# Projecting edge keys and values beside a neighbour sum, and moving the last layer's one-hot matrices to ScalarE

### What is the reference?

```python
# layer 1
neigh_sum = segment_sum(h[src], dst)
h_NN = h.sum(0) - neigh_sum
x = x + normalise(h_NN) @ W.T + b
# layer 3: 8 heads of 16
q = (h @ Wq.T + bq).reshape(n, 8, 16)
k = (edge_attr_128 @ Wk.T + bk).reshape(e, 8, 16)       # one row for each edge
v = (edge_attr_128_n2 @ Wv.T + bv).reshape(e, 8, 16)
score = einsum('ehd,ehd->eh', q[src], k) * 0.25
m = segment_max(score, src)
ex = exp(score - m[src])
w = ex / (segment_sum(ex, src)[src] + 1e-16)
x = x + segment_sum(v * w[..., None], src).reshape(n, 128) @ Wo.T + bo
```

### Which lines change?

`sum_edges` gets the raw edge keys and values and the two weights. Beside each of the first 403 groups (206250 edges in chunks of 512; the last chunk overlaps the one before it) it loads one chunk of raw keys and values in order, turns both on TensorE ahead of the group's sum, projects both behind it, and stores keys, values and a one behind each head's value as one row of 264 numbers in a table `kv_rows` in HBM. ScalarE does the four copies out of PSUM, behind the index copy of the same group in its program. In `attention_edges` the gathers of raw rows, the turns, the projections and their copies are gone: four gathers of 264 numbers a row, in a ring of four groups, bring finished keys and values, and VectorE reads them from SBUF. The one-hot matrices of that stage are made by five activations on ScalarE (`relu(1 - |slot - lane|)`), where VectorE compared before. The turned `Wk` and `Wv` are made ahead of the neighbour sum.

```diff
+KVW = D + D + 8
+NKV = -(-E // GE)
+KVP = NKV // U
+KVX = NKV - KVP * U
...
+def sum_edges(nc, const, tag, slots, group_block, table, acc, keys, values, wk, wv, kv):
...
+        def chunk_rows(k, last):
+            return slice(E - GE, E) if last else bass.ds(k * GE, GE)
+        def chunks_loop(engine, body):
+            for r in range(U):
+                body(r, r, True, False, True, False)
+            with engine.Fori(1, KVP) as i:
+                for r in range(U):
+                    body(i * U + r, r, False, False, True, False)
+            with engine.Fori(KVP, NG // U - 1) as i:
+                for r in range(U):
+                    body(i * U + r, r, False, False, False, False)
+            for r in range(U):
+                body(NG - U + r, r, False, True, r < KVX, r == KVX - 1)
+        def chunk_of(k, r, last):
+            return KVP * U + r if last else k
...
+                def load(c, r, tail):
+                    if not (isinstance(c, int) and c < 2):
+                        sp.wait_ge(s_turn, c * 2 - 2)
+                    for t, a in ((0, keys), (1, values)):
+                        sp.dma_start(raw[:, r % 2, t, :, :], a[chunk_rows(c, tail), :].rearrange("(p j) d -> p j d", j=G)
+                                     ).then_inc(s_raw[r % 2], 16)
+                def store(c, r, tail):
+                    sp.wait_ge(s_taken, c * 2 + 2)
+                    if tail:
+                        for n in range(2):
+                            sp.wait_ge(s_both[n], 16 * ((c + 1 - n) // 2))
+                    sp.dma_start(kv[chunk_rows(c, tail), :].rearrange("(p j) d -> p j d", j=G), both[:, r % 2, :, :]
+                                 ).then_inc(s_both[r % 2], 16)
+                load(0, 0, False)
+                for r in range(U):
+                    load(r + 1, (r + 1) % U, False)
+                    store(r, r, False)
...
             @block.scalar
             def _(act):
                 act.wait_ge(s_slot, 16)
-                def index(k, r, first, last):
+                act.wait_ge(s_ones, 1)
+                def turned_copy(c, r):
+                    for t in range(2):
+                        act.wait_ge(s_turn, c * 2 + (t + 1))
+                        nc.scalar.copy(turned[:, t, :], turn_ps[:, t, :]).then_inc(s_turned, 1)
+                def take(c, r):
+                    act.wait_ge(s_proj, c * 2 + 1)
+                    if not (isinstance(c, int) and c < 2):
+                        act.wait_ge(s_both[r % 2], (c - r) * (16 // 2) + (r // 2) * 16)
+                    nc.scalar.copy(both[:, r % 2, :, 0:D], proj_ps[:, 0, :].rearrange("p (j d) -> p j d", j=G)).then_inc(s_taken, 1)
+                    act.wait_ge(s_proj, c * 2 + 2)
+                    nc.scalar.copy(both[:, r % 2, :, D:KVW].rearrange("p j (h c) -> p j h c", h=8)[:, :, :, 0:16],
+                                   proj_ps[:, 1, :].rearrange("p (j h c) -> p j h c", j=G, h=8)).then_inc(s_taken, 1)
+                def group(k, r, first, last, chunk, tail):
                     if not first:
                         act.wait_ge(s_rows[r], (k - r) * (16 * G // U))
                     nc.scalar.copy(idx[:, r, :], slot[:, bass.ds(k * G, G), 1]).then_inc(s_idx, 1)
-                groups_loop(act, index)
+                    if chunk:
+                        turned_copy(chunk_of(k, r, last), r)
+                        take(chunk_of(k, r, last), r)
+                chunks_loop(act, group)
             @block.tensor
             def _(pe):
-                def add_up(k, r, first, last):
+                def turn(c, r):
+                    for t in range(2):
+                        if t == 0:
+                            pe.wait_ge(s_raw[r % 2], (c - r) * (32 // 2) + (r // 2 + 1) * 32)
+                        if not (isinstance(c, int) and c == 0):
+                            pe.wait_ge(s_turned, c * 2 + (t - 1))
+                        for j in range(G):
+                            mm = pe.transpose(turn_ps[:, t, j * P:(j + 1) * P], raw[:, r % 2, t, j, :], const["ident"][:, :])
+                        mm.then_inc(s_turn, 1)
+                def project(c, r):
+                    for t, w in ((0, wk), (1, wv)):
+                        pe.wait_ge(s_turned, c * 2 + (t + 1))
+                        if not (isinstance(c, int) and c == 0):
+                            pe.wait_ge(s_taken, c * 2 + (t - 1))
+                        for j in range(G):
+                            mm = pe.matmul(proj_ps[:, t, j * D:(j + 1) * D], turned[:, t, j * P:(j + 1) * P], w[:, :],
+                                           start=True, stop=True)
+                        mm.then_inc(s_proj, 1)
+                def add_up(k, r, first):
                     pe.wait_ge(s_rows[r], (k - r) * (16 * G // U) + 16 * G)
                     pe.wait_ge(s_hot, k + 1)
                     if not first:
                         mm = pe.matmul(sum_ps[:, r, 0:D], hot[:, r, j, :], rows[:, r, j, :],
                                        start=(j == 0), stop=(j == G - 1))
                     mm.then_inc(s_sum, 1)
-                groups_loop(pe, add_up)
+                def group(k, r, first, last, chunk, tail):
+                    if chunk:
+                        turn(chunk_of(k, r, last), r)
+                    add_up(k, r, first)
+                    if chunk:
+                        project(chunk_of(k, r, last), r)
+                chunks_loop(pe, group)
...
-def attention_edges(nc, const, tag, slots, group_block, keys, values, wk, wv, queries, shift, acc):
+def attention_edges(nc, const, tag, slots, group_block, kv, queries, shift, acc):
...
                 def gather(k, r, first, last):
                     pool.wait_ge(s_idx, k + 1)
-                    if not (first and r < 2):
-                        pool.wait_ge(s_row_ps, k * 2 - 2)
+                    if not first:
+                        pool.wait_ge(s_msg, k + (1 - U))
                     pool.sem_inc(s_past, 1)
-                    for t, ring, s in ((keys, krow, s_krow), (values, vrow, s_vrow)):
-                        for j in range(G):
-                            nc.gpsimd.indirect_dma_start(
-                                ring[:, r % 2, j, :], None, t[:, :],
-                                bass.IndirectOffsetOnAxis(ap=idx[:, r, j:j + 1], axis=0)).then_inc(s[r % 2], 16)
+                    for j in range(G):
+                        nc.gpsimd.indirect_dma_start(
+                            rows[:, r, j, :], None, kv[:, :],
+                            bass.IndirectOffsetOnAxis(ap=idx[:, r, j:j + 1], axis=0)).then_inc(s_rows[r], 16)
                 groups_loop(pool, gather)
-                for r in range(2):
-                    pool.wait_ge(s_krow[r], NG // 2 * 16 * G)
-                    pool.wait_ge(s_vrow[r], NG // 2 * 16 * G)
+                for r in range(U):
+                    pool.wait_ge(s_rows[r], NG // U * 16 * G)
...
                 def index(k, r, wait=True):
                     if wait:
-                        act.wait_ge(s_vrow[r % 2], (k - r) * (16 * G // 2) + (r // 2 - U // 2 + 1) * 16 * G)
+                        act.wait_ge(s_rows[r], (k - r) * (16 * G // U))
                     nc.scalar.copy(idx[:, r, :], slot[:, bass.ds(k * G, G), 2]).then_inc(s_idx, 1)
-                def key_rows(k, r):
-                    act.wait_ge(s_row_ps, k * 2 + 1)
-                    nc.scalar.copy(krow_t[:, :], row_ps[:, :]).then_inc(s_row_t, 1)
+                def one_hot(k, r):
+                    if not (isinstance(k, int) and k == 0):
+                        act.wait_ge(s_hot, k)
+                    for j in range(G):
+                        nc.scalar.activation(apart[:, j * P:(j + 1) * P], const["lanes"][:, :], ACT.Abs, scale=-1.0,
+                                             bias=slot[:, bass.ds(k * G + j, 1), 0].bitcast(F32)).then_inc(s_apart, 1)
+                    act.wait_ge(s_apart, k * G + G)
+                    nc.scalar.activation(hot[:, r, :, :].rearrange("p j n -> p (j n)"), apart[:, :], ACT.Relu,
+                                         bias=1.0, scale=-1.0).then_inc(s_hot, 1)
                 def turned(k, r):
                     act.wait_ge(s_hot_ps, k + 1)
                     nc.scalar.activation(far[:, r % 2, :], hot_ps[:, :], ACT.Copy, bias=-FAR, scale=FAR).then_inc(s_far, 1)
...
                 def rescale(k, r):
                     act.wait_ge(s_drop, k + 1)
                     nc.scalar.activation(scale[:, r % 2, :], drop[:, r % 2, :], ACT.Exp).then_inc(s_scale, 1)
                 def group(k, r, first, last):
+                    act.wait_ge(s_z, k + 1)
+                    nc.scalar.activation(w[:, :, :], z[:, :, :], ACT.Exp).then_inc(s_w, 1)
                     if not last:
                         index(k + U, r)
-                    act.wait_ge(s_z, k + 1)
-                    nc.scalar.activation(w[:, :], z[:, :, :].rearrange("p j h -> p (j h)"), ACT.Exp).then_inc(s_w, 1)
```

(110 more changed lines are left out.)

### What does the profiler show before the change?

The page is one execution under the profiler, slowest core; times in us unless marked ns, Lnnn a source line. Parts: engine busy times, 40 slices in busy tenths (PEclk is TensorE's granted clock), DMA queues, the critical chain, the costliest instruction groups (busy, mean ns, idle before and its releaser), DMA issues. The chain is left out here.

```text
span 22293.3 us, 376543 instructions
## 1 busy us (share of the span) xinstructions
PE 13865.4 (62%) x97116; PEld 12661.5 (57%) x97116; DVE 13158.8 (59%) x44848; ACT 6581.7 (30%) x18377; POOL 13788.2 (62%) x14201
## 2 busy tenths in 40 slices
PE   3222322247777677776444457777678888888887
PEld 1111011137777577775333347777678888888887
DVE  4222422238888588887111138888757777777775
ACT  0000000015555355554000015555423333333332
POOL 4777477746666466664777726666445555555554
PEclk7555555569999788898555558888888888888887
DMA  0000000022222422124211132212321111111113
GB/s 11 2 2 2 11 2 2 2 35 49 48 48 49 42 49 48 48 48 46 51 51 51 51 32 48 47 47 47 35 41 41 41 41 41 41 41 41 41 41 34
DMA packets 565859, 804.95 MB, mean 36 GB/s; under 512 B 354446, under 2 KB 387560, under 8 KB 564708
## 3 DMA queue, kind: packets, MB, share of 16 engines
q0 software_dynamic: 453888, 747.18, 16.1%
q1 hardware_dynamic: 111076, 50.16, 1.8%
HBM read 765.68 MB, written 30.75 MB: 36 GB/s over the span
## 5 line engine op out<-in xcount | busy, mean ns | idle before, releaser
L1490 DVE CUSTOM_DVE_ANT_0 e_junk<-e_spread_ps,e_far 128x512 bf16<-128x512 f32 x3648 | 2476.8, 689 | 1124.9 <-PE e_spread_ps L1412 993.7
L1288 POOL DMA_INDIRECT e_krow<-in_edge_attr,e_idx x1824 | 1772.7, 972 | 2040.0 <-PE e_row_ps L1377 1295.3
L419 POOL DMA_INDIRECT e_rows<-table,e_idx x1824 | 1795.0, 984 | 1298.2 <-issue 549.8
L1412 PE MATMUL e_spread_ps<-ident,e_score 128*128 128x128 f32 x14592 | 2455.1, 302 | 37.8 <-DVE e_gmax L1490 37.7
L419 POOL DMA_INDIRECT e0b_rows<-table,e0b_idx x1824 | 1769.8, 970 | 1136.8 <-issue 535.7
L419 POOL DMA_INDIRECT e0f_rows<-table,e0f_idx x1824 | 1801.7, 988 | 1071.6 <-issue 544.6
L965 POOL DMA_INDIRECT e_rows<-h_rows,e_idx x1824 | 1777.6, 975 | 733.8 <-issue 476.5
L1288 POOL DMA_INDIRECT e_vrow<-in_edge_attr_n,e_idx x1824 | 1722.4, 944 | 555.8 <-issue 490.3
L206 POOL DMA_INDIRECT by_target<-t_send,t_pos x1620 | 1568.2, 968 | 736.4 <-issue 449.7
L206 POOL DMA_INDIRECT by_source<-s_send,s_pos x1620 | 1566.9, 967 | 736.2 <-issue 446.7
L1412 PEld LDWEIGHTS e_spread_ps<-ident,e_score 128*128 128x128 f32 x14592 | 1977.8, 158 | 67.2 <-DVE e_gmax L1490 67.1
(11 more groups left out here) (405 smaller groups left out, 37694.4 us busy)
## 6 DMA issues: line engine op xcount, KB each, us to landing
e0f_rows<-table,e0f_idx POOLq DMA_INDIRECT x1824
e0b_rows<-table,e0b_idx POOLq DMA_INDIRECT x1824
e_rows<-h_rows,e_idx POOLq DMA_INDIRECT x1824
e_rows<-table,e_idx POOLq DMA_INDIRECT x1824
e_krow<-in_edge_attr,e_idx POOLq DMA_INDIRECT x1824
e_vrow<-in_edge_attr_n,e_idx POOLq DMA_INDIRECT x1824
by_target<-t_send,t_pos POOLq DMA_INDIRECT x1620
by_source<-s_send,s_pos POOLq DMA_INDIRECT x1620
```

The lines of the kernel that those rows point to most:

```text
L419: nc.gpsimd.indirect_dma_start(rows[:, r, j, :], None, table[:, :], bass.IndirectOffsetOnAxis(ap=idx[:, r, j:j + 1], axis=0)).then_inc(s_r ...
L1288: nc.gpsimd.indirect_dma_start(ring[:, r % 2, j, :], None, t[:, :], bass.IndirectOffsetOnAxis(ap=idx[:, r, j:j + 1], axis=0)).then_inc(s[r ...
L1412: mm = pe.transpose(spread_ps[:, h % 2, j * P:(j + 1) * P], score[:, r % 2, j, h:h + 1].to_broadcast([P, P]), const["ident"][:, :])
L1490: nc.vector.tensor_tensor_reduce(junk[:, h % 2, :], spread_ps[:, h % 2, :], far[:, r % 2, :], 1.0, -2 * FAR, ALU.add, ALU.max, gmax[:, h:h ...
```

### How long did it take before?

| Stretch of the span | PE busy | DVE busy | ACT busy | POOL busy | granted PE clock |
|---|---|---|---|---|---|
| whole span, 22293.3 us | 13865.4 | 13158.8 | 6581.7 | 13788.2 | 0.5 to 0.9 |
| 5000 to 8500 us (a graph attention) | 2611.8 | 2801.6 | 1908.8 | 2214.1 | 0.89 |
| 12000 to 12900 us (mostly neighbour sum) | 355.8 | 169.7 | 34.1 | 683.4 | 0.50 |
| 18000 to 22000 us (attention over edges) | 3376.7 | 2913.6 | 1229.2 | 2384.5 | 0.90 |

### What happened to the run time?

Change in run time: +14.8%.

The changed kernel takes 25603.01 us (median of three, 25597.03 to 25606.94) against 22301.83 us: a ratio of 1.1481, with a 95% interval of 1.146 to 1.1501. The profiled execution has a span of 25605.2 us.

The account below looks back on a forecast made before the run. The neighbour sum was to lose its prefetch, each projected group becoming a serial chain of issues, landing, sum, projections and copies, while the attention gained: 22302 + 3420 - 870, about 24850 us, between 23900 and 25500.

Parts of the forecast that it names:

- The direction: Whole kernel: slower than before, chance 0.96; same 0.01, faster 0.03.
- the main cause: Neighbour sum: ScalarE's projection copies precede the next index copy, so gather k+1 cannot be issued before sum k is done.
- The growth of the neighbour sum: Neighbour sum: 403 projected groups and 53 old ones make 5930 us, 3420 more than before.
- A group with a projection: Neighbour sum: each projected group takes 14.0 us, chosen between 14.8 and, at the attention's clock level, 11.7.
- The stage after: Neighbour sum in the changed kernel: 5930 us, from 403 projected groups at 14.0 us and 53 old ones.
- The stage before: Neighbour sum before the change: GpSimd's gather issue sets the pace, 2511 us for 456 groups, 5.5 us each.
- The landing: Neighbour sum, projected group: 2.95 us from the end of the last issue to the sum.
- the index copy and all hand-overs: Neighbour sum, projected group: index copy and hand-overs together take about 0.4 us.
- the gain in the attention: Edge attention: TensorE's 3.7 us shorten mainly VectorE's 2.2 us wait for spreads; 1.9 us less a group, about 870 us.
- The way to the other side: Neighbour sum: if index copies run ahead, it stays issue-bound near 5.5 us a group; kernel near 21500 us; faster 0.03.

### Why was the prediction right on the neighbour sum and wrong on the attention?

**The direction and the main cause were right.** The forecast was 24850 us, 23900 to 25500, slower because the gathers of the neighbour sum lose their prefetch. The kernel took 25603.01 us, above that range. The main cause is the order on ScalarE: the index copy that lets GpSimd issue the next four gathers stands behind the copies of this group's projections, those wait for TensorE's projections, which stand behind this group's sum, which waits for this group's rows. GpSimd's wait for the index copy grew from 192.7 to 3713.8 us. With the index copies alone put four groups ahead, the kernel took 22564.41 us: 3039 of the 3301 us are gone by the place of one small copy.

**The growth of the neighbour sum came out near the forecast, in part by luck.** It was put at 3420 us, and the stage grew by 3390, from 2342.2 to 5731.8 us. A group with a projection was put at 14.0 us, a choice between sums of 14.8 us at TensorE's lower clock level and 11.7 at the higher. There are 403 such groups, the first 400 and three of the last four. With 2342.2 / 456 = 5.14 us for each of the 53 others, (5731.8 - 53 x 5.14) / 403 = 13.55 us are left for each; the granted clock, 0.66 at 10600 to 16000 us, lies nearer to the lower level (0.5) than to the higher (1). The stage after, forecast at 5930 us, was thus about 200 us too high. The stage before was too high too: the 2511 us and 5.5 us a group are the busy and idle time of GpSimd's row, and 168.3 us of that idle time lie ahead of the first gather. The two errors took each other out but for 30 us.

Within the sum some terms were off as well. The landing, from the end of a group's last issue to its sum, was put at 2.95 us from one group before; in two neighbouring groups after it was 3.89 and 1.84 us, and by the records of groups 4 to 399 its mean is 1.92. The first issue began 0.85 us after the end of the index copy, where about 0.4 was taken for the index copy and all hand-overs. The Trainium skill, "Perfetto Trace Analysis", section "DMA Instruction — SWDGE (GPSIMD)", says that the profiled end of such an instruction is that of its descriptors and not of the data; the trace agrees, as the two sums begin 3.89 and 1.84 us after the last issue of their group ends.

**The step that failed is the gain in the attention.** It was put at 1.9 us a group, 870 us: TensorE loses 3.7 us a group of turns and projections, and that was to shorten the 2.2 us a group for which VectorE waited for spreads (the scores that TensorE spreads over the lanes, of which VectorE takes each head's maximum). The loop got 21.8 us shorter, 0.05 us a group. Three things stood in the place of the gain.

First, most of the wait for spreads did not belong to the work that went away. The timeline of one group before shows its four waits, and with them the projection of the values and the next look-up. The first wait stands behind the look-up (the matmuls that hand every edge the new maximum, or shift, of its node), the last two behind the sum and behind the query look-up, and the change leaves all three steps where they were:

```profile
18306.92 0.69 DVE L1490 CUSTOM_DVE_ANT_0 e_junk<-e_spread_ps,e_far 128x512 bf16<-128x512 f32 x1 [0.46 <-PE e_spread_ps L1412]
...
18311.20 0.69 DVE L1490 CUSTOM_DVE_ANT_0 e_junk<-e_spread_ps,e_far 128x512 bf16<-128x512 f32 x1 [0.31 <-PE e_spread_ps L1412]
...
18313.89 0.69 DVE L1490 CUSTOM_DVE_ANT_0 e_junk<-e_spread_ps,e_far 128x512 bf16<-128x512 f32 x1 [0.64 <-PE e_spread_ps L1412]
...
18315.22 0.69 DVE L1490 CUSTOM_DVE_ANT_0 e_junk<-e_spread_ps,e_far 128x512 bf16<-128x512 f32 x1 [0.63 <-PE e_spread_ps L1412]
18315.31 1.06 PE L1392 MATMUL e_value_ps<-att_wv,e_vrow_t 128*128 128x128 f32 x8
...
18318.60 1.06 PE L1420 MATMUL e_misc_ps<-e_new,e_hot_t 128*128 128x8 f32 x8 [2.23 <-DVE e_new L1506]
```

and one group after, its three:

```profile
21507.48 0.69 DVE L1543 CUSTOM_DVE_ANT_0 e_junk<-e_spread_ps,e_far 128x512 bf16<-128x512 f32 x1 [0.85 <-PE e_spread_ps L1475]
...
21513.28 0.69 DVE L1543 CUSTOM_DVE_ANT_0 e_junk<-e_spread_ps,e_far 128x512 bf16<-128x512 f32 x1 [0.35 <-PE e_spread_ps L1475]
...
21514.61 0.69 DVE L1543 CUSTOM_DVE_ANT_0 e_junk<-e_spread_ps,e_far 128x512 bf16<-128x512 f32 x1 [0.63 <-PE e_spread_ps L1475]
```

The last two are 1.27 us of the 2.2 us before and still 0.98 us after. The second, 0.31 us, stood behind the turn of the values and went; the first grew from 0.46 to 0.85 us. Over the stage the wait for spreads fell by only 0.28 us a group, from 2.18 to 1.90. And the projection of the values, 1.06 us, ran just ahead of the look-up, where TensorE then waited for VectorE anyway; without it that wait is longer, 2.82 us a group instead of 1.93.

Second, TensorE's clock fell, for which the prediction had no term. With less work and that longer wait the granted clock of the stage went from 0.90 to 0.80, and the look-up behind that wait went from a mean of 261 to 305 ns. In the group after, eight records of spreads just behind the look-up take nearly twice as long as eight later ones:

```profile
21506.19 1.95 PE L1475 MATMUL e_spread_ps<-ident,e_score 128*128 128x128 f32 x8
...
21513.82 1.04 PE L1475 MATMUL e_spread_ps<-ident,e_score 128*128 128x128 f32 x8
```

VectorE pays for it: its wait for the look-up grew from 0.85 to 1.29 us a group. With eight unused matmuls a group put into TensorE's wait, the clock was 0.95 and the loop 344 us shorter, 0.75 us a group: work was added and the stage got faster. The Trainium skill, "TensorE: Matmul & The Clock Gate", section "What's actually happening", says that "the default state is throttled, and activity releases the throttle"; this pair of runs agrees, 0.80 without and 0.95 with the added activity, while with four added matmuls the clock stayed at 0.81.

Third, in the changed kernel the 0.69 us comparison that left VectorE is worth nothing: put back there alone, the loop took 5825.9 us instead of 5822.9. VectorE's busy time grew by 0.44 us a group, and its idle time fell by as much.

So of the work that went away, 3.7 us of TensorE and 0.69 us of VectorE in each group, 1.9 us a group were booked as gain though few of them ended a wait, and 0.05 us came. With the gain at nothing, the forecast would have been 22302 + 3420 = 25722 us. With the eight added matmuls and the clock of 0.95 the loop is 365 us shorter than in the kernel before, 0.80 us a group, so the lower clock is not the whole of what was missing.

**The way to the other side** was put at 21500 us, with the index copies running ahead. The run that made them do so took 22564.41 us, so that way was too cheap by about 1060 us: the attention's 870 us weren't there, and the stage took 2658.2 us with the projections beside it, 316 us above the stage before. Even with its prefetch the change is 1.2% slower than the kernel before.

**What stays open** is what sets the clock of the attention. Four added matmuls left it at 0.81 and eight raised it to 0.95, while the kernel before had 0.90 with the same wait ahead of the look-up, 1.93 us a group, as the run with four. Not run, and so not shown, are the index copies ahead together with the eight matmuls, and the move of the one-hot matrices in the kernel before.

### What carries over to other kernels?

When work is set beside a loop that runs ahead of its data, look at every engine's program for the small instruction that starts the next transfer, and keep it ahead of anything that waits for the current one; here one 0.20 us copy in the wrong place cost 3039 us. Before a removed step is booked as a gain, find in the timeline which wait it ends: waits behind steps that stay will stay too. And taking work from TensorE can lower its granted clock, here from 0.90 to 0.80, which the steps that remain then pay for.

### What was not expected of the hardware?

Eight extra, unused matmuls a group made the loop of the edge attention 6% shorter (5479.2 against 5822.9 us), at a granted clock of 0.95 against 0.80; half as many changed neither. Loads, stores and gathers together moved 209 GB/s in the neighbour sum once its index copies ran ahead again, and GpSimd's issue of one gather stayed at 957 ns, where it was 975 ns in the kernel before.
